# Second mean sums of a graph network: row squares summed by ScalarE from the bank instead of by VectorE from reloaded rows

## The edit

When ScalarE has copied a bank of agg2 to SBUF it also runs four Squares on the bank, one a node tile, each with a sum over the row, into a table `k.squares` of all 392 tiles; only then does it report the bank as emptied and refill it. VectorE's squaring is gone, with its buffers and semaphores; the inverse root waits for `emptied` instead. The sums are loaded once, five groups behind, for the scaling. The table shares the memory of `k.first_place`, which a later stage fills. Number and order of the Newton steps stay.

```diff
@@ aggregate
+        if squares is not None:
+            square_sink = sb("square_sink", [P, Q, C])
...
@@ aggregate, scalar: empty
                         elif q == 0:
                             last = a.activation(kept[:, u, :, :], bank[:, u * Q:(u + 1) * Q, :], ACT.Copy)
+                    if squares is not None:
+                        for q in range(Q):
+                            last = a.activation(square_sink[:, q, :], bank[:, u * Q + q, :], ACT.Square, accum_out=squares[:, ds(g * Q + q, 1)])
                     last.then_inc(sm["emptied"], 1)
                     act.wait_ge(sm["emptied"], g + 1)
...
@@ class MeanNormalise -> RowNormalise, sync
         def load(i, u):
             g = i * DEEP + u
             if after(i, u, DEEP):
-                sp.wait_ge(sm["squared"], g - (DEEP - 1))
+                sp.wait_ge(sm["out"], g - (DEEP - 1))
             sp.wait_ge(self.summed_up[u], i * 16 + 16)
-            sp.dma_start(self.s[:, u, :, :], rows_of(self.sums, g)).then_inc(sm[f"sums{u}"], 16)
-
-        def load_again(i, u):
-            g = i * DEEP + u
-            if after(i, u, DEEP):
-                sp.wait_ge(sm["out"], g - (DEEP - 1))
-            sp.dma_start(self.z[:, u, :, :], rows_of(self.sums, g)).then_inc(sm[f"again{u}"], 16)
+            sp.dma_start(self.z[:, u, :, :], rows_of(self.sums, g)).then_inc(sm[f"sums{u}"], 16)
...
-            for lag, step in ((0, load), (5, load_again), (10, store)):
+            for lag, step in ((5, load), (10, store)):
...
@@ vector
-        def square(i, u):
-            dve.wait_ge(sm[f"sums{u}"], i * 16 + 16)
-            dve.sem_inc(sm["passed"], 1)
-            if after(i, u, 1):
-                dve.wait_ge(sm["squared"], i * DEEP + u)
-            for q in range(Q):
-                last = v.tensor_tensor_reduce(out=self.sink[:, q, :], in0=self.s[:, u, q, :], in1=self.s[:, u, q, :], scale=1.0, scalar=0.0,
-                                              op0=ALU.mult, op1=ALU.add, accum_out=self.squares[:, u * Q + q:u * Q + q + 1])
-            last.then_inc(sm["squared"], 1)
...
-                dve.wait_ge(sm["squared"], b * DEEP + width // Q)
-                link(b, 0, v.scalar_tensor_tensor(x, self.squares[:, 0:width], 1.0 / C, k.inv_deg2[:, cols], ALU.mult, ALU.mult))
+                dve.wait_ge(self.emptied, b * DEEP + width // Q)
+                link(b, 0, v.scalar_tensor_tensor(x, k.squares[:, cols], 1.0 / C, self.square_scale[:, cols], ALU.mult, ALU.mult))
...
-            if live(*before_by(i, u, 2)):
-                square(*before_by(i, u, 2))
             if live(*before_by(i, u, 8)):
                 normalise(*before_by(i, u, 8))
```

More of the change, by code:

```diff
@@ L281, in tensor, with aggregate @@
         pe.wait_ge(self.sm["built"], 1)
-def aggregate(nc, k, name, table, rows_of_edges, out, before=None, scale=None, tally=None, weights=None, floor=False, beside=None, first_scale=None):
+def aggregate(nc, k, name, table, rows_of_edges, out, before=None, scale=None, tally=None, weights=None, floor=False, beside=None, first_scale=None, squares=None):
     BLOCKS, REST = ET // RING, ET % RING
@@ L321, in aggregate @@
         if beside is not None:
-            beside.allocate(nc, ctx, out, [sm[f"written{u}"] for u in range(BANKS)])
+            beside.allocate(nc, ctx, out, [sm[f"written{u}"] for u in range(BANKS)], sm["emptied"])
+        if squares is not None:
+            square_sink = sb("square_sink", [P, Q, C])
         def quads(eng, body, node_step, lag, close=None):
@@ L656, in __init__, with allocate @@
                         + ["turned", "copied", "near", "self", "kept", "added"])
-    def allocate(self, nc, ctx, sums, summed_up):
+    def allocate(self, nc, ctx, sums, summed_up, emptied):
         def sb(nm, shape, dt=F32):
@@ L774, in vector @@
         return step
-class MeanNormalise:
+class RowNormalise:
     LAST = 8
@@ L782, with __init__, allocate @@
     LINKS = 14
[L784 to L788, removed]
-        def sb(nm, shape, dt=F32):
[L790 to L795, removed]
+    def __init__(self, nc, k, name, out, square_scale, out_scale):
+        self.nc, self.k, self.name, self.out = nc, k, name, out
+        self.square_scale, self.out_scale = square_scale, out_scale
+        self.sm = phase(nc, name, [f"{s}{u}" for s in ("sums", "stored") for u in range(DEEP)] + ["root", "out"])
+    def allocate(self, nc, ctx, sums, summed_up, emptied):
+        def sb(nm, shape, dt=F32):
+            return ctx.enter_context(nc.sbuf_tensor(f"{self.name}_{nm}", shape, dt))
+        self.sums, self.summed_up, self.emptied = sums, summed_up, emptied
+        self.z, self.o = sb("z", [P, DEEP, Q, C]), sb("o", [P, DEEP, Q, C])
+        self.factor = sb("factor", [P, NT])
         self.x, self.y, self.t = sb("x", [P, self.BLOCK]), sb("y", [P, self.BLOCK]), sb("t", [P, self.BLOCK])
@@ L816, in store @@
             sp.wait_ge(sm["out"], g + 1)
-            sp.dma_start(rows_of(self.y2, g), self.o[:, u, :, :]).then_inc(sm[f"stored{u}"], 16)
+            sp.dma_start(rows_of(self.out, g), self.o[:, u, :, :]).then_inc(sm[f"stored{u}"], 16)
         def body(i, u):
-            for lag, step in ((0, load), (5, load_again), (10, store)):
+            for lag, step in ((5, load), (10, store)):
                 if live(*before_by(i, u, lag)):
@@ L866, in root @@
                 newton(b, 10, x, y, t)
-                link(b, 13, v.tensor_tensor(self.factor[:, cols], y, k.y_scale[:, cols], ALU.mult))
+                link(b, 13, v.tensor_tensor(self.factor[:, cols], y, self.out_scale[:, cols], ALU.mult))
         def normalise(i, u):
             g = i * DEEP + u
-            dve.wait_ge(sm[f"again{u}"], i * 16 + 16)
+            dve.wait_ge(sm[f"sums{u}"], i * 16 + 16)
             if after(i, u, DEEP):
@@ L2153, in allocate @@
     k.inv_deg2 = sb("inv_deg2", [P, NT])
-    k.first_place = sb("first_place", [P, NT])
+    k.first_place = k.squares = sb("first_place", [P, NT])
     k.src_lo = sb("src_lo", [P, ET])
@@ L2227, in program @@
         aggregate(nc, k, "agg1", near, k.src_row, h1, before=start, scale=k.inv_deg, floor=True, beside=MeanProducts(nc, k, ins, x1, near2, start2))
-        aggregate(nc, k, "agg2", near2, k.src_row, sums, before=start2, first_scale=k.degree, beside=MeanNormalise(nc, k, y2))
+        aggregate(nc, k, "agg2", near2, k.src_row, sums, before=start2, first_scale=k.degree,
+                  beside=RowNormalise(nc, k, "l1n", y2, k.inv_deg2, k.y_scale), squares=k.squares)
         aggregate(nc, k, "agg3", y2, k.src_row, sums, before=y2, scale=k.inv_root, beside=GcnHidden(nc, k, ins, y3))
```

## The computation

```python
def _sage_conv(h, src, dst, n_nodes, W_self, W_neigh, b):
    msg = h[src]
    agg = jax.ops.segment_sum(msg, dst, num_segments=n_nodes)
    deg = jax.ops.segment_sum(jnp.ones_like(dst, dtype=h.dtype), dst, num_segments=n_nodes)
    mean = agg / jnp.maximum(deg, 1.0)[:, None]
    return h @ W_self + mean @ W_neigh + b
...
h = _sage_conv(x, src, dst, n_nodes, W_self1, W_neigh1, b1)
h = jax.nn.relu(h)
h = _sage_conv(h, src, dst, n_nodes, W_self2, W_neigh2, b2)
...
x = _layernorm(x + _L1_gnn_ref(...), axis=-1)
```

## The kernel as it stood

| | |
|---|---|
| measured, median of 3 | 6842.87 us (6840.24 to 6845.47) |
| profiled execution, span | 8108.8 us |
| PE busy | 4744.2 us (59%) |
| DVE (VectorE) busy | 4205.1 us (52%) |
| ACT (ScalarE) busy | 2487.9 us (31%) |
| POOL (GpSimd) busy | 4263.8 us (53%) |
| the stage agg2 in the trace | about 2690 to 3362 us |

### Profiler output for the unedited kernel

How to read it: one execution, slowest core, us unless ns; L and a number is a source line. 1 busy time by engine, 2 the same in 40 slices (tenths; PEclk the granted TensorE clock), 3 DMA queues, 4 the chain that set the end, 5 groups by cost and what they waited for, 6 DMA issues and landing times. The chain is left out here.

```text
span 8108.8 us, 130531 instructions
## 1 busy us (share of the span) xinstructions
PE 4744.2 (59%) x26165; PEld 3751.7 (46%) x26166; DVE 4205.1 (52%) x13751; ACT 2487.9 (31%) x6182; POOL 4263.8 (53%) x4642
## 2 busy tenths in 40 slices
PE   4666666688688654468676574444444444416557
PEld 2454555577577554357554453223232332315445
DVE  4666666365255346435375485444444444465438
ACT  1455555356420331142042192111111111102129
POOL 6666660035645566566566644555455545427740
PEclk7777778998799765678787596666666666657669
DMA  1222224678598678657554293111111111113348
GB/s 47 65 65 64 65 62 143 215 283 319 172 313 278 200 225 281 204 180 246 154 170 130 84 311 96 50 50 48 46 50 45 51 48 50 43 50 109 86 130 293
DMA packets 616838, 1119.27 MB, mean 138 GB/s; under 512 B 124786, under 2 KB 133392, under 8 KB 616336
## 3 DMA queue, kind: packets, MB, share of 16 engines
q1 hardware_dynamic: 299984, 547.66, 20.4%
q10 hardware_dynamic: 183456, 334.05, 12.1%
q0 software_dynamic: 133280, 236.29, 11.4%
HBM read 675.98 MB, written 441.55 MB: 138 GB/s over the span
## 5 line engine op out<-in xcount | busy, mean ns | idle before, releaser
L520 PE MATMUL agg_bank<-agg_msgs,agg_onehot 128*128 x7840 | 1417.0, 339 | 822.9 <-DVE agg_onehot L465 439.0
L520 PEld LDWEIGHTS agg_bank<-agg_msgs,agg_onehot 128*128 128x128 f32 x7840 | 1249.3, 242 | 1021.2 <-issue 1017.1
L465 DVE TENSOR_TENSOR agg_onehot<-iota,rel 128x512 f32<-128x512 f32 x1176 | 809.9, 689 | 1002.7 <-PE agg_bank L520 337.7
L383 POOL DMA_INDIRECT agg_msgs<-near,agg_rows x784 | 793.9, 1013 | 514.0 <-PE agg_bank L520 234.2
L383 POOL DMA_INDIRECT agg_msgs<-y,agg_rows x784 | 803.1, 1024 | 426.8 <-issue 212.7
L1774 POOL DMA_INDIRECT by_source<-score_line,score_places x392 | 393.5, 1004 | 803.2 <-issue 803.2
L1823 PE MATMUL score_look<-score_rounded,score_loT 128*128 128x392 bf16 x392 | 178.0, 454 | 752.8 <-DVE score_rest L1965 350.5
L1454 POOL DMA_INDIRECT mlp_xs<-in_x,mlp_rows x392 | 406.6, 1037 | 259.9 <-issue 128.7
L564 ACT ACTIVATE agg_kept<-agg_bank 128x512 f32<-128x512 f32 x294 | 175.5, 597 | 1158.3 <-PE agg_bank L520 766.1
L380 POOL DMA_INDIRECT agg_weight<-weights,agg_rows x392 | 415.4, 1060 | 170.9 <-issue 103.7
L562 ACT ACTIVATE agg_kept<-agg_bank,inv_root 128x128 f32<-128x128 f32 x784 | 226.8, 367 | 890.2 <-PE agg_bank L520 619.7
(11 more groups left out here) (355 smaller groups left out, 11925.7 us busy)
## 6 DMA issues: line engine op xcount, KB each, us to landing
sums<-agg_kept ACTq DMA_DIRECT2D x490, 256.0 KB
agg_first<-start ACTq DMA_DIRECT2D x196, 256.0 KB
agg_first<-y ACTq DMA_DIRECT2D x196, 256.0 KB
messages<-mlp_m SPq DMA_DIRECT2D x98, 256.0 KB
agg_first<-in_x ACTq DMA_DIRECT2D x98, 256.0 KB
agg_msgs<-messages SPq DMA_DIRECT2D x98, 256.0 KB
l_z<-sums SPq DMA_DIRECT2D x98, 256.0 KB
x<-l_o POOLq DMA_DIRECT2D x98, 256.0 KB
```

The costliest lines, as they stand in the source:

```text
L383: pool.indirect_dma_start(msgs[:, j, :], None, table[:, :], bass.IndirectOffsetOnAxis(ap=rows[:, third, j:j + 1], axis=0)).then_inc(sm[f"g ...
L465: nc.vector.tensor_tensor(onehot[:, j, :, :], k.iota[:, 0:P].unsqueeze(1).to_broadcast([P, Q, P]), k.rel[:, ds(i * (4 * Q) + j * Q, Q)].un ...
L520: t.matmul(bank[:, column[q], :], onehot[:, j, q, :], messages[:, slot[q], :], start=False, stop=True, skip_group_check=True)\
```

## On the chip

The edit cost 0.53% of the run time.

The kernel after takes 6874.59 us (median of 4, 6866.65 to 6890.01) against 6841.77 us of the kernel before on the same chip: a ratio of 1.0053, 95% interval [1.0039, 1.0066] (the two medians alone give 1.0048). The forecast was 6808 us, range 6765 to 6845; the strongest way to the other side had been put at about 6880 us.

What follows compares the result with a forecast made beforehand. It took VectorE, then the gathers, to bound the second half, with bank slack in the first: 67 gained less 25 delay is 42 us profiled, scaled by 0.84 to about 35, so 6808 us, range 6765 to 6845.

Steps and rivals of the forecast that it cites:

- the strongest way to the other side: Second mean sums: first half loses 90 us, gathers hold second half's gain to 50; about 6880 us; chance of slower 0.13.
- The cost of a group: First half, ScalarE: four Squares between emptying copy and refill add 1.2 to 1.5 us a group, 75 to 90 us in all.
- three other banks give slack, so I count about a third as delay: First half: of 75 to 90 us added ScalarE work, 25 us becomes delay, perhaps 10 to 60.
- The second term: Second half: taking squares and second loads off VectorE shortens it from 402 us to near 335, 67 less.
- the next limit is near: Second half: POOL's 225 gathers and the gaps between them need some 296 us; the end of node work adds about 25.

## Afterwards

### Why the prediction was wrong

**The main cause.** In the first half of the stage, before VectorE normalises anything, the kernel after is paced by ScalarE's serial round of one node group: copy the bank, refill it, start the store, wait for the refill, start the next load, read and wait for the next count. In the kernel before this round was already close to the limit. It takes 3.18 us in its most common form and 3.41 us on average, for 66 groups in 237.1 us, though ScalarE is busy only 126 us of it. The four Squares with their readouts stand between copy and refill, where nothing overlaps them: the refill came 1.04 us later (1.77 for 0.73 us) and the round became 1.03 us longer (4.21 for 3.18). The half grew from 237.1 to 288.3 us, and VectorE's wait for refilled banks from 51.6 to 103.1 us. With the same Squares moved behind the refill, and ScalarE busier still, it took 238.7 us and the kernel 6816.3 us, a ratio of 0.9979 to the kernel before. With the Squares alone added to the kernel before, the kernel took 1.0074 of it and this half 291.3 us. With the Squares reading the SBUF copy but again ahead of the refill, the half took 292.9 us: the place counts, not the source.

**Why the round and not the wait for one bank.** The edges come in the order of the nodes. So when VectorE waits for the bank that ScalarE has just refilled, for the group four ahead, the groups between are built, and ScalarE, which copies the next of them, does not wait for TensorE. In the kernel before a one-hot starts at 2562.22 us, 0.32 us after such a refill ends. Counted by the sorted targets, the 11th to the 51st copy start 6.6 to 9.0 us after the last one-hot of their group was finished (8.6 to 12.2 us in the kernel after), and the matmuls of a quad take only 1.2 to 2 us. These copies follow in a pattern of 3.18, 3.18, 3.56 and 3.37 us that repeats with ScalarE's loop of four groups and not with the edges. A turn of this loop takes 13.3 us before, 17.4 us after, and 14.1 us with the Squares behind the refill.

**Why not all of it counted.** GpSimd's gathers were the other limit of this half, just above ScalarE's rounds. In the kernel before, 176 gathers cost 176.7 us and 57.0 us of idle time between them, 233.7 of 237.1 us, and only 10.4 us of that are waits for TensorE. ScalarE started the copy of its 64th group 222.7 us into the half, 14 us before its end; in the kernel after it did so at 286.0 us, 2 us before the end, and the gathers waited 60.6 us for TensorE. So some 12 us of added ScalarE time were free and the rest counted in full: the 64th copy came 63.3 us later and the half grew by 51.3. The other kernels follow the same rule. With the Squares behind the refill this copy came 11.5 us later and the half grew by only 1.6 us; with Squares that sum nothing it came 40.5 us later and the half grew by 28.5; with the Squares reading the SBUF copy it was 68.2 and 55.8 us.

**The cost of a group: near in size, in part by luck.** The prediction put the Squares of a group at 1.2 to 1.5 us, from a 367 ns activation; the delay measured 1.04 us. It left the readouts out, which was too little, and took activations as hardly overlapping, which was too much: with readouts a Square starts every 0.25 us, and without them four take 0.78 us in all and the refill is late by 0.68 us.

**The step that failed: "three other banks give slack, so I count about a third as delay".** That gave 25 us; 51.3 were measured, against some 64 groups x 1.04 = 67 us if all of it had counted, so three quarters did. Banks give slack against single late groups, but not against a round of ScalarE that is itself the slowest step. The reasoning took ScalarE's 117 busy of 270 us as room. But about 1.2 us of a round of 3.18 us is time of its queue which no row counts as busy. It stands ahead of nearly every copy, 1.2 to 1.4 us in most and about 1.6 us in one of four, in both kernels alike, put down to TensorE in some rows and to "issue" in others. The interval from copy to copy, the same 3.17 to 3.19 us again and again, would have shown it. So would the other profile have: the intervals of 3.18 us are in that of 8108.8 us too, but among others of 4 to 11 us, which made the average 4.2 us for the 61 groups copied before 2960 us and looked like room.

**The second term that failed: the gain of the second half, right in kind, too large.** Here VectorE also normalises, and taking its squares away was to shorten the half. A gain of 67 us was forecast, 402 down to 335; 27.2 was measured, 351.7 down to 324.5. The length afterwards was nearly right. The length before was not, since the profile that it was read from was an execution 18.5% longer than the timed ones; 17 us of it also lie ahead of the first normalisation, which starts at 2977.2 us there and not at the 2960 us of the cut. The prediction scaled its difference by 0.84, which does not mend this: what bounds the half after the change, the gathers, had not become longer by that factor. VectorE did lose its work, 261.5 down to 183.9 us, or 77.6 us. The half gave only a third of that back, because GpSimd's gathers take over as the limit: VectorE's waits for gathered rows rose from 27.0 to 64.7 us. In the kernel after, 215 gathers cost 218.1 us and 75.4 us of idle time between them, of which only 10.1 are waits for TensorE (in the kernel before 217 gathers cost 223.0 and 94.4 us, with 29.1 of such waits): 293.5 us, and the last gather starts 295.4 us into this half. The remaining 29 us are the end of the node work. That "the next limit is near", at some 296 us and 25 behind it, was right. In the kernel after with its Squares left out, this half was 328.9 us and the whole kernel took 0.9968 of the kernel before, about 23 us less: that is the whole benefit of what the change takes away.

**The sum.** Forecast -67 + 25 = -42 us in the profile; measured -27.2 + 51.3 = +24.1 us. Of the 66 us between the two, 40 are the gain of the second half and 26 the delay of the first. The timed difference is larger, about 36 us (0.53%; 27 to 45 by its interval). The rest lies outside the stage in these two profiles, 8.5 us ahead of it and 8.0 us behind; whether that belongs to the change or to the difference of single executions (the stage starts between 2394 and 2411 us in the seven profiles) stays open. The strongest way to the other side, that the extra work falls wholly on the ring of banks while the gathers hold the gain down, was in the main what happened. Its 90 and 50 us were both too large, so that its 6880 us came within 6 us of the result partly by luck.

**What stays open.** No run shortened ScalarE's round, so that this would gain nothing in the kernel before, where the gathers fill 233.7 of 237.1 us, is read from the trace and not measured. The 16.5 us that lie outside the stage have no cause shown. Why one profiled execution of the same kernel was 18.5% longer than the timed ones is not known either.

### What to carry to other kernels

Before moving work to an engine because it is busy less than half of the time, measure the interval between two of its rounds in the stretch concerned: where the interval repeats to a hundredth of a microsecond, as the 3.18 us did here, the engine's own stream is near the limit, however idle it looks. Work added to such a stream belongs behind the instruction that others wait for, where its issues and waits can cover it. A second limit close by decides how much of the added time counts: here the gathers left some 12 us free. And compare the profiled execution's time with the timed ones before taking differences from it.

### What the runs showed of the hardware

- A Square of 128x128 with a row sum takes 284 ns from PSUM and 293 ns from SBUF, and its readout is a row of its own, 217 and 186 ns. They overlap: Squares start 0.25 us apart from PSUM with the sums, 0.29 to 0.30 from SBUF, and four without sums take 0.78 us together. The Trainium skill ("ScalarE: Activation LUTs", section "What ACT_TABLE_LOAD costs") gives an activation with immediate scale and bias 186 ns + 0.833 ns an element, 293 ns here as an estimate: the measurement agrees from SBUF, and from PSUM it is 3% shorter.
- Four Squares with sums that ScalarE ran in time that was idle before, behind the refill, cost its round 0.23 us in place of 1.03.
- TensorE's granted clock in the first half, a mean over its two levels of 1.2 and 2.4 GHz, fell from 0.80 to 0.71 of full speed with the change, although TensorE has the same matmuls; its busy time rose from 156.8 to 175.8 us. It also waited longer for the one-hots, 108.5 us for 68.7. With the Squares behind the refill the clock was 0.79, without them 0.83, and with the Squares added to the kernel before 0.70: it is lower where the half is longer. No run tells how much the clock adds to the half; while VectorE waits for refilled banks, it is ScalarE that holds the next quad back.
